# Selective scan: the convolution's border moved from ScalarE to GpSimd and VectorE, and five C products from VectorE to GpSimd

**Profiler page.** The page is one execution under the profiler, slowest core; times in us unless marked ns, Lnnn a source line. Parts: engine busy times, 40 slices in busy tenths (PEclk is TensorE's granted clock), DMA queues, the critical chain, the costliest instruction groups (busy, mean ns, idle before and its releaser), DMA issues. The chain is left out here.

```text
span 546.4 us, 7135 instructions; the slowest of 8 cores (541.7 to 546.4 us)
## 1 busy us (share of the span) xinstructions
PE 439.6 (80%) x2294; PEld 182.5 (33%) x2308; DVE 441.6 (81%) x529; ACT 372.9 (68%) x746; POOL 238.9 (44%) x232
## 2 busy tenths in 40 slices
PE   1924888999999999989859778786787879787686
PEld 1500222222222222217343334443343335443343
DVE  4558988888898886138775879899999999999576
ACT  1410076778778878960717899999999998886052
POOL 3050100001210300001410588798898999998341
PEclk9985699999999999999989998798978989999799
DMA  8558285311303001000000853421340340000002
GB/s 180 145 164 216 104 174 119 78 48 36 77 5 81 12 12 21 19 4 0 0 1 22 144 127 78 96 81 29 74 91 20 78 96 1 1 2 1 0 0 77
DMA packets 31465, 34.33 MB, mean 63 GB/s; under 512 B 8196, under 2 KB 21749, under 8 KB 31429
## 3 DMA queue, kind: packets, MB, share of 16 engines
q1 hardware_dynamic: 31429, 33.89, 26.2%
HBM read 23.96 MB, written 7.50 MB: 58 GB/s over the span
## 5 line engine op out<-in xcount | busy, mean ns | idle before, releaser
L519 DVE TENSOR_REDUCE attn_maxima<-attn_p 128x1 f32<-128x1024 f32 x128 | 149.9, 1218 | 25.9 <-PE attn_p L686 24.0
L605 ACT ACTIVATE attn_probs<-attn_p 128x512 f32<-128x512 f32 x256 | 132.3, 623 | 31.5 <-PE attn_p L698 17.3
L1134 POOL TENSOR_TENSOR scan_hc<-scan_h,scan_cq 128x512 f32<-128x512 f32 x96 | 121.5, 1286 | 18.5 <-DVE scan_h L1208 12.0
L1544 PE MATMUL scan_in<-const_ident,scan_inT 128*128 128x128 f32 x512 | 86.3, 298 | 38.0 <-DVE scan_h L1208 31.3
L1375 ACT ACTIVATE scan_decay<-scan_dtq,const_a 128x512 f32<-128x512 f32 x120 | 85.9, 716 | 11.6 <-DVE scan_h L1208 10.8
L1544 PEld LDWEIGHTS scan_in<-const_ident,scan_inT 128*128 128x128 f32 x512 | 59.7, 150 | 99.2 <-DVE scan_h L1208 65.4
L1208 DVE TENSOR_TENSOR_SCAN scan_h<-scan_decay,scan_carry,scan_in 128x512 f32<-128x512 f32 x64 | 77.9, 1266 | 0.0
L1208 DVE TENSOR_TENSOR_SCAN scan_h<-scan_decay,scan_in 128x512 f32<-128x512 f32 x64 | 75.4, 1207 | 2.0 <-PE scan_in L1544 2.0
L684 PE MATMUL attn_p<-attn_k,attn_q_lo 64*128 64x512 bf16 x128 | 53.1, 416 | 22.5 <-DMA attn_k<-qk_parts 12.2
L712 PE MATMUL attn_p<-attn_probs,attn_v 128*32 128x512 f32 x512 | 68.2, 604 | 0.9 <-ACT attn_probs L605 0.8
L1126 POOL TENSOR_TENSOR scan_inT<-scan_dtxT,scan_bT 128x1024 f32<-128x1024 f32 (+1 forms) x38 | 61.2, 1613 | 15.5 <-ACT scan_bT L1342 14.1
(11 more groups left out here) (191 smaller groups left out, 590.3 us busy)
## 6 DMA issues: line engine op xcount, KB each, us to landing
scan_dtq<-dt_rows SPq DMA_DIRECT2D x32, 256.0 KB, 5.2
qk_parts<-attn_parts SPq DMA_DIRECT2D x16, 256.0 KB
attn_q_lo<-qk_parts SPq DMA_DIRECT2D x24, 128.0 KB, 3.3
attn_q_hi<-qk_parts SPq DMA_DIRECT2D x24, 128.0 KB, 4.2
attn_k<-qk_parts SPq DMA_DIRECT2D x24, 128.0 KB, 6.0
dt_rows<-scan_dt SPq DMA_DIRECT2D x8, 256.0 KB, 2.4
scan_cq<-c_rows SPq DMA_DIRECT2D x8, 192.0 KB, 6.9
const_x<-x SPq DMA_DIRECT2D x2, 512.0 KB, 6.4
```

The lines of the kernel that those rows point to most:

```text
L519: nc.vector.tensor_reduce(maxima[i][:, c:c + 1], psM[m % 2][:, :], AX.X, ALU.max, negate=True)\
L605: nc.scalar.activation(probs[s % 2][:, h, :], psT[BANK[GH * s + h]], ACT.Exp, scale=SCALE)\
L1134: nc.gpsimd.tensor_tensor(hc[n % NHC][:, :], h[:, n % NH, :], cq[:, quad_of(n), span_of(chunk_of(n))], ALU.mult).then_inc(pool_weighed, 1)
L1544: tr = nc.tensor.transpose(bank(psI, n % NI)[:, t * P:(t + 1) * P], inT[:, m % 2, t, member, :, :].rearrange("p s c -> p (s c)"), const.id ...
```

**Starting point.**

| | us |
|---|---|
| median of 3 runs (549.25 to 551.81) | 550.86 |
| the profiled execution's own time | 548.19 |
| its span, first to last instruction, slowest core (6) | 546.4 |
| spans of the eight cores | 541.7 to 546.4 |
| TensorE busy | 439.6 (80%) |
| VectorE busy | 441.6 (81%) |
| ScalarE busy | 372.9 (68%) |
| GpSimd busy | 238.9 (44%) |

**Task.**

```python
x = L0_attn_a_x                                   # 8 x 1024 x 256, f32
x = x + attention(layernorm(x), ...)
x = x + ffn(layernorm(x), ...)
x = x + selective_scan_block(layernorm(x), ...)   # the change is here
x = x + ffn(layernorm(x), ...)

# selective_scan_block, d_inner 512, d_state 16, convolution over 4 tokens
x_inner = x @ x_proj_w.T
xc = silu(causal_depthwise_conv(x_inner, conv_w) + conv_b)   # padding 3 on the left
B, C = x @ B_proj_w.T, x @ C_proj_w.T
delta = softplus(x @ dt_proj_w.T + dt_proj_b)
A = -exp(A_log)
# for each token t:
h = exp(delta_t[:, None] * A) * h + delta_t[:, None] * B_t[None, :] * xc_t[:, None]
y_t = sum_over_states(h * C_t) + D * xc_t
return y @ out_proj_w.T
```

**Patch.** The 24 edge steps and the 12 border columns of ScalarE go. At step 16 GpSimd forms the border terms of all four blocks at once, in six operations on tiles of 4 x 3, 4 x 2 and 4 x 1 columns. For each block of the second half VectorE adds them to the last tap's term of the first three tokens in one operation, ahead of its taps. In the quads 1, 3, 5, 7 and 9 only member 5's product is left to VectorE, and member 2's is GpSimd's; ScalarE's wait before the copy of C counts accordingly.

```diff
-    DVE_WEIGHS = (2, 5)
+    DVE_WEIGHS, FEWER, FEWER_AT = (2, 5), (5,), (1, 3, 5, 7, 9)
...
-    EDGE = ((0, 0), (1, 0), (2, 0), (0, 1), (1, 1), (0, 2))
-    EDGE_AT = (1, 7, 15, 21)
+    EDGES_AT = 16
...
-    on_dve = lambda n: member_of(n) in DVE_WEIGHS
+    on_dve = lambda n: member_of(n) in (FEWER if n // GU in FEWER_AT else DVE_WEIGHS)
...
+            def edges():
+
+                pool.wait_ge(tap0_ready, DB)
+                weight = lambda n, cols: const.conv_w[:, :, n:n + 1].to_broadcast([P, DB, cols])
+                nc.gpsimd.tensor_tensor(edge[:, :, :], tail[:, :, :], weight(0, PAD), ALU.mult).then_inc(edge_steps, 1)
+                pool.wait_ge(edge_steps, 1)
+                nc.gpsimd.tensor_tensor(edge[:, :, :], edge[:, :, :], const.conv_b[:, :].unsqueeze(2).to_broadcast([P, DB, PAD]),
+                                        ALU.add).then_inc(edge_steps, 1)
+                for n in range(1, PAD):
+                    cols = PAD - n
+                    if n > 1:
+                        pool.wait_ge(edge_steps, 2 * n)
+                    nc.gpsimd.tensor_tensor(edge_term[:, :, 0:cols], tail[:, :, n:PAD], weight(n, cols), ALU.mult)\
+                        .then_inc(edge_steps, 1)
+                    pool.wait_ge(edge_steps, 2 * n + 1)
+                    nc.gpsimd.tensor_tensor(edge[:, :, 0:cols], edge[:, :, 0:cols], edge_term[:, :, 0:cols], ALU.add)\
+                        .then_inc(edge_steps, 1)
...
+                if n == EDGES_AT:
+                    edges()
...
                 if n == 0:
                     dve.wait_ge(tap0_ready, i + 1)
+                    if i >= DB:
+
+                        dve.wait_ge(edge_steps, 2 * PAD)
+                        nc.vector.scalar_tensor_tensor(xc[:, d, first:first + PAD], x_bank(i)[:, 0:PAD],
+                                                       const.conv_w[:, d, PAD:PAD + 1], edge[:, d, :], ALU.mult, ALU.add)\
+                            .then_inc(bordered, 1)
                 else:
                     dve.wait_ge(conv_steps, conv_count(i, n))
+                    if i >= DB:
+                        dve.wait_ge(bordered, i - DB + 1)
...
                 if i < 4:
                     nc.scalar.activation(tail[:, d, :], x_bank(i)[:, HALF - PAD:HALF], ACT.Copy)
                 else:
-
-                    act.wait_ge(edge_steps, DB * len(EDGE))
-                    for col in range(PAD):
-                        nc.scalar.activation(xc[:, d, HALF + col:HALF + col + 1], x_bank(i)[:, col:col + 1], ACT.Identity,
-                                             scale=const.conv_w[:, d, PAD:PAD + 1], bias=edge[:, d, col:col + 1])
                     cols = slice(HALF + PAD, T)
...
-            def edge_step(d, step):
-
-                col, n = EDGE[step]
-                before = const.conv_b[:, d:d + 1] if n == 0 else edge[:, d, col:col + 1]
-                if step == 0:
-                    act.wait_ge(tap0_ready, d + 1)
-                elif n > 0:
-                    act.wait_ge(edge_steps, len(EDGE) * d + EDGE.index((col, n - 1)) + 1)
-                nc.scalar.activation(edge[:, d, col:col + 1], tail[:, d, col + n:col + n + 1], ACT.Identity,
-                                     scale=const.conv_w[:, d, n:n + 1], bias=before).then_inc(edge_steps, 1)
...
-                    act.wait_ge(dve_weighed, len(DVE_WEIGHS) * m)
+                    act.wait_ge(dve_weighed, dve_count(GU * m - 1))
...
-                for d, at in enumerate(EDGE_AT):
-                    if 0 <= n - at < len(EDGE):
-                        edge_step(d, n - at)
```

More of the change, by code:

```diff
@@ L1012, in selective_scan @@
         c_stage = st.sb("c_stage", [BC, T])
-        tail, edge = st.sb("tail", [P, DB, PAD]), st.sb("edge", [P, DB, PAD])
+        tail, edge, edge_term = (st.sb(n, [P, DB, PAD]) for n in ("tail", "edge", "edge_term"))
         norm = Norm(st, const.exponent, inT[:, 0, 0:2, :, :, :].rearrange("p a g s c -> p (a g s c)").rearrange("p (t c) -> p t c", c=D))
@@ L1028, in selective_scan @@
         x_product, dt_product, bc_product = (st.sem(f"{n}_product") for n in ("x", "dt", "bc"))
-        edge_steps = st.sem("edge_steps")
+        edge_steps, bordered = st.sem("edge_steps"), st.sem("bordered")
         tap0_ready, conv_steps, silu_steps, xc_ready = (
```

**Outcome.** The edit saved 1.3% of the run time.

| | before, us | after, us |
|---|---|---|
| median | 551.34 (4 runs) | 544.46 (4 runs, 543.02 to 544.62) |
| profiled execution's own time | 548.19 | 543.02 |
| its span, slowest core | 546.4 (core 6) | 541.2 (core 7) |

The ratio is 0.9873, with a 95% interval from 0.9838 to 0.9909: 6.9 us faster, between 5.0 and 8.9.

What follows compares the result with a forecast made beforehand. Before 425 us full ScalarE holds up VectorE, which sets the pace afterwards. Waits 4 us plus VectorE's work 2.7 make 6.7, less 2 for GpSimd's lag, 4.7 us faster: 546.2 us, from 541.5 to 551.0.

Steps and rivals of the forecast that it cites:

- Term 1: Scan before 425 us: VectorE's waits for ScalarE, about 9 us, shrink by somewhat under half, a gain of 4 us.
- Term 2: Scan: VectorE loses five C products, 3.3 us, and gains small border operations, 0.6 us; net gain 2.7 us.
- Term 3: Scan: GpSimd takes 7.9 us more, becomes fullest up to 425 us, gives lag back slowly; 2 us taken off.
- strongest rival: Scan: late GpSimd makes TensorE's sums, ahead of next inputs, stall the recurrence; end 3 us later, 554; slower had 0.10.

**Why the prediction was right, and which terms were mis-sized.**

The forecast was 546.2 us, 4.7 us faster; the change took 544.46 against 551.34, 6.9 us faster (5.0 to 8.9). The direction and the main mechanism held. Of the three terms of the sum, one gain was forecast somewhat too small (the waits for ScalarE, 4 us), one too large (VectorE's own work, 2.7), and a loss was taken off that did not come (GpSimd's load, 2). These errors partly cancel, so that the sum came within about 2 us is in part luck. Below, "the first 64" is the time from the start of the first to the start of the 65th of the 128 recurrences, as the median of the eight cores.

**The main cause: 36 short operations left ScalarE's queue, and VectorE no longer waits as long for the softplus, the first tap and the silu that stand behind them.** With the border alone moved, and all C products where they were, the first 64 took 108.5 us instead of 113.3 and the kernel 547.01 us instead of 551.31. With the whole change made but the same 36 operations run by ScalarE into unused tiles, the first 64 took 113.4 us and the kernel 550.68, as if nothing had changed. The granted clock is no rival: on cores at 0.91 or 0.92 the first 64 took 112.6 to 113.3 us before and 108.5 to 109.5 with the border alone moved. The timeline shows how. Before, ScalarE's rows and the VectorE row that waited for them (start, us):

```profile
320.42 0.39 ACT L1303 ACTIVATE scan_edge<-scan_tail,scan_edge,const_conv_w 128x1 f32<-128x1 f32 x1
320.70 0.72 ACT L1375 ACTIVATE scan_decay<-scan_dtq,const_a 128x512 f32<-128x512 f32 x1
...
323.28 0.39 ACT L1303 ACTIVATE scan_edge<-scan_tail,const_conv_b,const_conv_w 128x1 f32<-128x1 f32 x1
...
324.67 0.59 ACT L1318 ACTIVATE y_product<-scan_soft 128x512 f32<-128x512 f32 x1
```

```profile
325.29 0.69 DVE L1174 TENSOR_TENSOR scan_dt<-scan_dt,y_product 128x512 f32<-128x512 f32 x1 [2.46 <-ACT y_product L1318]
```

The last part of the softplus (L1318) stands behind border steps in a queue that has no gap, and VectorE, which also works in order, waits 2.46 us for it with recurrences behind. After, the same place:

```profile
323.66 0.69 DVE L1201 TENSOR_TENSOR scan_dt<-scan_dt,y_product 128x512 f32<-128x512 f32 x1 [1.65 <-ACT y_product L1329]
```

**Term 1, the waits for ScalarE: forecast 4 us, measured 4.8 in the first 64 with the border alone.** The step was "somewhat under half of the 9 us of waits" for the softplus, the first tap and the silu. These three fell from 4.9 + 2.4 + 1.8 = 9.1 us to 3.0 + 1.3 + 0.9 = 5.2, that is by 3.9, so as far as it goes the step was sized right. What it left out is VectorE's wait for the inputs that TensorE turns, which fell from 2.0 to 1.2 us. In all, the idle time of VectorE in the first 64 fell from 10.5 us (113.30 - 102.81) to 6.3 (108.50 - 102.20). The 13.2 us that the prediction took from ScalarE are durations added up; in the first 64 ScalarE's busy time fell by 7.8 us.

**Term 2, VectorE's own work: forecast 2.7 us, counted in full; measured 0.2 us alone and 1.1 together with the border.** This step failed. It took the saved work as saved time, though the same prediction said that ScalarE and not VectorE was full there. With the products alone moved, VectorE had 2.2 us less to do in the first 64 and waited 2.0 us more; its wait for ScalarE's first tap rose from 2.4 to 4.2 us. Even with the border gone the four products of that stretch, 4 x 0.66 = 2.65 us, brought only 1.1. Part of that goes with the clock: at a granted clock of 0.97 the cores took 107.8 to 108.4 us with the border alone moved and 106.8 to 107.1 with the products as well, at 0.91 or 0.92 they took 108.5 to 109.5 and 107.8 to 109.6, which do not differ clearly. The fifth product, in quad 9, brought nothing: from the start of the 65th recurrence to that of the last the kernels take 91.9 and 92.1 us. The prediction called VectorE full after 425 us, and so it was, with 20.00 us busy between 425 and 445; with the product gone it was busy for 19.44 and waited 0.6 us for the softplus. From the 65th recurrence on, where that wait was 0.2 us in all before, it is with the change (us in total, times, longest):

```profile
DVE scan_dt L1201 <- ACT y_product L1329: 0.7, 2, 0.6
```

**Term 3, GpSimd's load: forecast 2 us lost, measured none.** GpSimd did become the fullest engine of the first 64 (101.8 of 106.9 us, with ScalarE at 101.1 and VectorE at 100.0), as forecast, but being full cost nothing yet. With the five products cut to 8 of 512 columns, GpSimd had 3.7 us less to do and the first 64 took 107.9 us, no less than the change's 107.4, and cores of equal granted clock agreed (at 0.91, 108.8 and 108.9 us against 108.9). That eight buffers of h and eight of h times C between the engines give the products room to come late is argued from the program; no run changed their number. Nor did a lag show later: from the start of the 65th recurrence to that of the last, the change and the kernel with the five products cut short both took 92.1 us. The cap exists a little further on: with one product moved in nine quads instead of five, the first 64 took 109.8 us, 2.4 more. The path is near to the one that the prediction gave as its strongest rival, in which the sums on TensorE wait for GpSimd and the next inputs stand behind them. The sums did wait (2.5 us on one core), but so did the turning of dt times x (2.9 us) and the next inputs themselves (2.3 us), all three for GpSimd; VectorE's wait for its inputs rose from 1.6 to 3.9 us. The rival's engine was right and its distance wrong.

The border and the products together give 4.8 + 1.1 = 5.9 us, which is also what the recurrences from first to last start lost (205.3 to 199.4 us, medians of the cores). The median time fell by 6.9 and that of the profiled executions by 5.2 (548.19 to 543.02). All three lie inside the interval, and no run tells them apart. In the profiled executions the slowest core gave 2.0 us back behind the last recurrence (39.5 us at a granted clock of 0.85, against 37.5 at 0.91), a term that the prediction did not have.

The Trainium skill's page "ScalarE: Activation LUTs", section "Rules for kernel authors", budgets about 0.3 us for each ACTIVATE and about 0.83 ns per element on top. By that, an estimate, 512 columns take 0.72 us and one column 0.30. This trace agrees for the decays of 512 columns, which took 0.72 us; the steps of one column took 0.38, somewhat more. The Trainium skill's page "GPSIMD Engine Reference", section "4.1 Engine selection", calls GpSimd about two times slower than VectorE on elementwise operations with two inputs; here the product took 1.28 us on GpSimd and 0.66 on VectorE, which took one input from PSUM, so the trace agrees.

**What to carry to other kernels.**

A queue that works in order and is full can pass every short operation in it on to whoever waits for its later results. Count the operations of one column too, for here the operation behind one started 0.28 us after it, against 0.62 for a decay of 512 columns. Work taken from an engine that waits for another is not yet time: here 2.2 us of it gave 0.2. Take it from the engine that is waited for, and check by putting the same operations back with outputs that nobody reads. The engine that becomes the fullest need not cost anything: GpSimd, busy for 95% of the first 64, did not, and with four more products it did. Look for the engine that waits for it.

**What the runs showed that was not expected.**

The durations of ScalarE's operations add up to more than they take from its queue. A border step of 0.39 us that starts at 320.42 is followed by the next operation at 320.70, 0.28 us on; the three border columns of 0.33 us each take 0.80 together. The 33 of these operations that stand in the first 64 recurrences add up to 24 x 0.38 + 9 x 0.33 = 12.1 us, and ScalarE's busy time fell by 7.8. Of these 7.8 us of queue, 4.8 came back as time, 61%; of the 12.1 it would be 40%.
